# First experts in units of 256 rows of one expert, with weights copied to a fixed place

## The diff under test

The unit of work becomes 256 rows of one expert: N / 256 + 8 - 1 = 23 units take the place of 39 tiles in 20 turns. Each unit has one expert, so VectorE copies both its weights and both its biases to a fixed place two units ahead, and ScalarE copies none. The up matmuls have 256 columns. The bias of the hidden layer is added within ScalarE's relu, in four activations of 256 columns that read PSUM; VectorE's addition falls away. The up results of a unit fill two banks, in turns two pairs of banks. The rows of a unit come in one DMA of 132 KB, and the padding written behind each expert's rows has 256 rows. In the plan that VectorE computes before the stage, tables of 39 x 8 become 23 x 8. The last block of a loop may be shorter than the others.

```diff
-TILES0 = N // P + E
-SLOTS0 = N + P
-NO_TILE = E * SLOTS0 // P
-TURNS2 = TILES0 // 2
+W = 2 * P
+TURNS2 = N // W + E - 1
+SLOTS0 = N + W
+NO_PAIR = E * SLOTS0 // W
...
-        w1, gotT = places(km_b1[:], [E * H], [2, P])
+        w1, gotT = places(km_b1[:], [E * H], [2, W])
         w2, = places(prod[:], [E * HC, D])
         b1 = sb("b1", [P, E * HC])
-        w1_now, = places(dft[:], [2, 2, H])
+        w1_now, w2_now, b1_now, b2_now = places(dft[:], [2, H], [2, HC, D], [2, HC], [2, D])
         b2, = places(acc[:], [E * D])
         plan_a, plan, y, wkv = places(
-            kspec[:], [TILES0, E], [3, TILES0], [RING4, 2, D], [GB, D])
-        hid, hidT = places(eo[:], [2, H], [2, HC, P])
+            kspec[:], [TURNS2, E], [3, TURNS2], [RING4, 2, D], [GB, D])
+        hidT, = places(eo[:], [2, HC, W])
         counts = sb("counts", [P, 2, E])
         tiles_i = sb("tiles_i", [P, 2, E], I32)
         tiles = sb("tiles", [P, 3, E])
-        expert_of = sb("expert_of", [P, TILES0])
-        experts_of = sb("experts_of", [P, TURNS2], I32)
...
-                wait(sp, s["rows_t2"], (j - 3) * 2)
+                wait(sp, s["rows_t2"], j - 3)
                 wait(sp, s["back2"], j - 3)
-                for u in range(2):
-                    column = sp.value_load(column_of[0:1, ds(j * 2 + u, 1)], min_val=0, max_val=NO_TILE)
-                    sp.dma_start(rows2[:, slot, u, :], x1_slots[ds(column * P, P), :]) \
-                        .then_inc(s["row2" + "abcd"[slot]], 16)
+                column = sp.value_load(column_of[0:1, ds(j, 1)], min_val=0, max_val=NO_PAIR)
+                sp.dma_start(rows2[:, slot], x1_slots[ds(column * W, W), :].rearrange("(p u) c -> p u c", u=2)) \
+                    .then_inc(s["row2" + "abcd"[slot]], 16)
 
...
-            sp.dma_start(x1_slots[NO_TILE * P:, :], no_rows[:]).then_inc(s["st_pad"], 16)
+            def no_pair(start):
+
+                sp.dma_start(x1_slots[ds(start, W), :].rearrange("(u p) c -> p u c", u=2),
+                             no_rows[:].unsqueeze(1).to_broadcast([P, 2, ROW])).then_inc(s["st_pad"], 16)
+
+            no_pair(NO_PAIR * W)
             sp.wait_ge(s["plan2"], 2)
             for e in range(E):
-                last = sp.value_load(tiles_i[0:1, 0, e:e + 1], min_val=P - 1, max_val=N + P - 1)
-                sp.dma_start(x1_slots[ds(last + (e * SLOTS0 - P + 1), P), :], no_rows[:]).then_inc(s["st_pad"], 16)
+                last = sp.value_load(tiles_i[0:1, 0, e:e + 1], min_val=W - 1, max_val=N + W - 1)
+                no_pair(last + (e * SLOTS0 - W + 1))
...
             def row_transposes2(i, q, ahead):
 
-                j, slot = i * 4 + q + ahead, (q + ahead) % 4
-                pe.wait_ge(s["row2" + "abcd"[slot]], (i + (q + ahead) // 4 + 1) * 32)
+                j, slot, a = i * 4 + q + ahead, (q + ahead) % 4, (q + ahead) % 2
+                pe.wait_ge(s["row2" + "abcd"[slot]], (i + (q + ahead) // 4 + 1) * 16)
+                wait(pe, s["x2"], j - 1)
                 for u in range(2):
-                    wait(pe, s["x2"], j * 2 + u - 1)
-                    nc.tensor.transpose(bank[6 + u][:, 0:P], rows2[:, slot, u, 0:D], ident[:]) \
-                        .then_inc(s["rows_t2"], 1)
-
-            def up2(j, a, u):
-                pe.wait_ge(s["x2"], j * 2 + u + 1)
-                pe.wait_ge(s[("w_in2a", "w_in2b")[u]], j + 1)
-                wait(pe, s["hid2"], j * 2 + u - 1)
+                    ins = nc.tensor.transpose(bank[6 + a][:, u * P:(u + 1) * P], rows2[:, slot, u, 0:D], ident[:])
+                ins.then_inc(s["rows_t2"], 1)
+
+            def up2(j, a):
+                pe.wait_ge(s["x2"], j + 1)
+                pe.wait_ge(s["w_up2"], j * 2 + 1)
                 for c in range(HC):
-                    ins = nc.tensor.matmul(bank[u][:, c * P:(c + 1) * P], w1_now[:, a, u, c * P:(c + 1) * P], gotT[:, u, :],
-                                           start=True, stop=True)
-                ins.then_inc(s["up2"], 1)
-
-            def down2(j, u, e):
-                pe.wait_ge(s["relu2"], j * 2 + u + 1)
-                wait(pe, s["y2"], j * 2 + u - 1)
+                    if c % 2 == 0:
+                        wait(pe, s["relu2"], j * 2 - 3 + c // 2)
+                    ins = nc.tensor.matmul(bank[4 * a + c // 2][:, (c % 2) * W:(c % 2 + 1) * W],
+                                           w1_now[:, a, c * P:(c + 1) * P], gotT[:, a, :], start=True, stop=True)
+                    if c % 2 == 1:
+                        ins.then_inc(s["up2"], 1)
+
+            def down2(j, a, k):
+                pe.wait_ge(s["relu2"], j * 2 + 2)
+                pe.wait_ge(s["w_down2"], j * 2 + 1)
+                wait(pe, s["y2"], j * 2 + k - 1)
                 for c in range(HC):
-                    ins = nc.tensor.matmul(bank[4 + u][:, 0:D], hidT[:, u, c, :],
-                                           w2[:, ds(e * HC + c, 1), :].rearrange("p a d -> p (a d)"),
-                                           start=(c == 0), stop=(c == HC - 1))
+                    ins = nc.tensor.matmul(bank[2 + k][:, 0:D], hidT[:, a, c, k * P:(k + 1) * P],
+                                           w2_now[:, a, c, :], start=(c == 0), stop=(c == HC - 1))
                 ins.then_inc(s["down2"], 1)
 
             def turn2(i, q, left):
                 j = i * 4 + q
-                e = experts(pe, j)
                 if left >= 1:
-                    for u in tiles_in(j + 1):
-                        up2(j + 1, (q + 1) % 2, u)
-                down2(j, 0, e[0])
+                    up2(j + 1, (q + 1) % 2)
+                down2(j, q % 2, 0)
                 if left >= 2:
                     row_transposes2(i, q, 2)
-                for u in tiles_in(j)[1:]:
-                    down2(j, u, e[u])
+                down2(j, q % 2, 1)
 
             row_transposes2(0, 0, 0)
-            for u in range(2):
-                up2(0, 0, u)
+            up2(0, 0)
             row_transposes2(0, 0, 1)
             blocks(pe, TURNS2, 4, turn2)
...
-            def hidden2(j, u, e):
-                v.wait_ge(s["up2"], j * 2 + u + 1)
-                wait(v, s["relu2"], j * 2 + u - 1)
-                nc.vector.tensor_tensor(hid[:, u, :].rearrange("p (c t) -> p c t", c=HC),
-                                        bank[u][:].rearrange("p (c t) -> p c t", c=HC),
-                                        b1[:, ds(e * HC, HC)].unsqueeze(2).to_broadcast([P, HC, P]), ALU.add) \
-                    .then_inc(s["hid2"], 1)
-
-            held = {}
-
-            def weights2(j, a):
-                e = experts(v, j)[0]
-                wait(v, s["up2"], (j - 2) * 2 + 1)
-                nc.vector.tensor_copy(w1_now[:, a, 0, :], w1[:, ds(e * H, H)]).then_inc(s["w_in2a"], 1)
+            def expert_at(j):
+                return v.value_load(expert_of[0:1, ds(j, 1)], min_val=0, max_val=E - 1)
+
+            def up_weights2(j, a, e):
+
+                wait(v, s["up2"], j * 2 - 2)
+                nc.vector.tensor_copy(w1_now[:, a, :], w1[:, ds(e * H, H)]).then_inc(s["w_up2"], 1)
+                wait(v, s["relu2"], j * 2 - 2)
+                nc.vector.tensor_copy(b1_now[:, a, :], b1[:, ds(e * HC, HC)]).then_inc(s["w_up2"], 1)
+
+            def down_weights2(j, a, e):
+
+                wait(v, s["down2"], j * 2 - 2)
+                nc.vector.tensor_copy(w2_now[:, a], w2[:, ds(e * HC, HC), :]).then_inc(s["w_down2"], 1)
+                wait(v, s["y2"], j * 2 - 2)
+                nc.vector.tensor_copy(b2_now[:, a, :], b2[:, ds(e * D, D)]).then_inc(s["w_down2"], 1)
 
             def turn2(i, q, left):
                 j, a, k = i * 4 + q, q % 2, i * 2 + q // 2
-                e = held[q] if q else experts(v, j)
-                if left >= 1:
-                    held[q + 1] = experts(v, j + 1)
-                    for u in tiles_in(j + 1):
-                        hidden2(j + 1, u, held[q + 1][u])
                 if left >= 2:
-                    weights2(j + 2, a)
+                    e = expert_at(j + 2)
+                    up_weights2(j + 2, a, e)
                 wait(v, s[("scat2a", "scat2b")[a]], k * 32)
-                v.wait_ge(s["row2" + "abcd"[q]], (i + 1) * 32)
+                v.wait_ge(s["row2" + "abcd"[q]], (i + 1) * 16)
                 nc.vector.tensor_copy(back[:, q, :], ids2[:, q, :]).then_inc(s["back2"], 1)
-                for u in tiles_in(j):
+                v.wait_ge(s["w_down2"], j * 2 + 2)
+                for u in range(2):
                     v.wait_ge(s["down2"], j * 2 + u + 1)
-                    nc.vector.tensor_tensor(y[:, a, u, :], bank[4 + u][:, 0:D], b2[:, ds(e[u] * D, D)], ALU.add) \
+                    nc.vector.tensor_tensor(y[:, a, u, :], bank[2 + u][:, 0:D], b2_now[:, a, :], ALU.add) \
                         .then_inc(s["y2"], 1)
+                if left >= 2:
+                    down_weights2(j + 2, a, e)
 
             for j in range(2):
-                weights2(j, j)
-            first = experts(v, 0)
```

(123 more changed lines are left out.)

## The computation

```python
logits = xf @ gate_w.T + gate_b
top1 = jnp.argmax(logits, axis=-1)
out = jnp.zeros_like(xf)
for e in range(n_experts):
    h = jax.nn.relu(xf @ w1[e].T + b1[e])
    y = h @ w2[e].T + b2[e]
    out = out + jnp.where((top1 == e)[:, None], y, jnp.zeros((), y.dtype))
```

## Where the time went without the edit

| what | value |
|---|---|
| median of three runs | 698.82 us (698.54 to 700.19) |
| the profiled execution's own time | 701.03 us |
| its span | 699.3 us |
| TensorE busy, matmuls | 521.5 us (75%) |
| VectorE, ScalarE, GpSimd busy | 338.7, 278.9, 316.4 us |
| granted TensorE clock, mean | 0.868 |
| first experts: first transpose starts | 258.93 us |
| first experts: last down matmuls end | 348.68 us |
| 300 to 350 us: TensorE busy, granted clock | 44.94 us, 1.00 |

### One profiled run, no edit

One profiled execution on the slowest core, in us unless ns is written; L12 is line 12 of the kernel. 1 busy time (PEld: TensorE's weight loads), 2 busy tenths in 40 slices (PEclk: granted clock), 3 DMA queues, 4 the chain that ended last, 5 costly groups with the idle time before them and its releaser, 6 DMA issues.

```text
span 699.3 us, 10995 instructions
## 1 busy us (share of the span) xinstructions
PE 521.5 (75%) x2974; PEld 424.4 (61%) x2975; DVE 338.7 (48%) x1064; ACT 278.9 (40%) x683; POOL 316.4 (45%) x342
## 2 busy tenths in 40 slices
PE   4989998989969419988916967742089999999800
PEld 2734756637648318888814756542079999999800
DVE  2227287585565525544536788762023333333236
ACT  2423254334001104444426578752034444444407
POOL 2217254474563432344330036767614555555545
PEclk9989999998989659999977877965579999999955
DMA  8699900000013121221121001111134434434175
GB/s 314 234 303 341 364 5 1 15 15 30 25 49 127 47 82 47 58 57 49 43 71 57 1 21 43 48 44 50 54 97 138 140 116 140 130 103 122 44 215 153
DMA packets 62398, 69.83 MB, mean 100 GB/s; under 512 B 7520, under 2 KB 55402, under 8 KB 61458
## 3 DMA queue, kind: packets, MB, share of 16 engines
q1 hardware_dynamic: 55442, 56.57, 26.4%
q0 software_dynamic: 6912, 12.75, 5.5%
HBM read 38.85 MB, written 32.00 MB: 101 GB/s over the span
## 4 chain that ended last, share of the span: by engine, by line
PE 58%; issue 12%; DVE 11%; POOL 9%; ACT 5%; DMA 4%; SPq 1%; POOLq 0%; DVEq 0%; ACTq 0%
PE bank L782 10%; PE bank L791 10%; PE bank L650 6%; PE bank L516 6%; PE bank L658 5%; PE bank L497 4%; PE bank L707 2%; PE bank L600 2%; POOL x_slots L1526 2%; POOL second L1606 2%; PE bank L469 2%; DVE acc L826 2%; DVE prod L838 2%; PE bank L472 1%; PE bank L732 1%
## 5 line engine op out<-in xcount | busy, mean ns | idle before, releaser
L1580 POOL DMA_INDIRECT back<-kspec,back x119 | 116.3, 978 | 147.3 <-DVE kspec L1030 57.1
L791 PE MATMUL bank<-spec,folded 128*128 128x128 f32 x640 | 83.9, 275 | 0.0
L791 PEld LDWEIGHTS bank<-spec,folded 128*128 128x128 f32 x640 | 80.6, 192 | 2.0
L782 PE MATMUL bank<-km_b,spec 128*128 128x256 f32 x320 | 78.0, 388 | 1.1 <-ACT km_b L1440 1.1
L1200 DVE TENSOR_SCALAR kspec<-bank,gated 128x128 f32<-128x128 f32 x80 | 28.1, 351 | 102.7 <-PE bank L791 102.7
L1446 ACT ACTIVATE folded<-bank 128x512 f32<-128x512 f32 x80 | 47.8, 597 | 62.6 <-PE bank L782 62.6
L516 PE MATMUL bank<-dft,spec 128*128 128x256 f32 x256 | 61.5, 394 | 8.0 <-POOL spec L1497 7.8
L1606 POOL DMA_INDIRECT first<-dft,pos x32 | 31.3, 980 | 73.1 <-DVE res_rows L1161 63.7
L782 PEld LDWEIGHTS bank<-km_b,spec 128*128 128x128 f32 x320 | 58.8, 194 | 8.5 <-issue 0.9
L497 PE MATMUL bank<-eo,dft 128*128 128x512 f32 x128 | 60.7, 620 | 2.8 <-DVE conv L850 2.1
L516 PEld LDWEIGHTS bank<-dft,spec 128*128 128x128 f32 x256 | 49.6, 199 | 18.5 <-POOL spec L1497 8.6
(11 more groups left out here) (196 smaller groups left out, 940.8 us busy)
## 6 DMA issues: line engine op xcount, KB each, us to landing
second<-blank SPq DMA_DIRECT2D x1, 5280.0 KB, 24.2
first<-blank SPq DMA_DIRECT2D x1, 5280.0 KB, 39.3
gated<-first SPq DMA_DIRECT2D x40, 132.0 KB, 2.1
xs<-second SPq DMA_DIRECT2D x40, 132.0 KB, 2.2
back<-blank SPq DMA_DIRECT2D x1, 4096.0 KB, 32.8
zs<-back SPq DMA_DIRECT2D x6, 512.0 KB, 7.1
gated<-x_slots SPq DMA_DIRECT2D x40, 66.0 KB, 1.9
km_b<-in_kernel_dft SPq DMA_DIRECT2D x3, 768.0 KB, 9.3
```

The costliest lines, as they stand in the source:

```text
L782: ins = nc.tensor.matmul(bank[4 * a + c // 2][:, (c % 2) * 2 * P:(c % 2 + 1) * 2 * P], fc[:, u, c * P:(c + 1) * P], pairT[:, a, :], start= ...
L791: ins = nc.tensor.matmul(bank[2 + k][:, 0:D], hid1[:, a, c, k * P:(k + 1) * P], proj[:, u, c, :], start=(c == 0), stop=(c == HC - 1))
L1580: nc.gpsimd.indirect_dma_start(out=dst, out_offset=bass.IndirectOffsetOnAxis(ap=back[:, q, u:u + 1], axis=0), in_=y[:, buffer, u, :], in_o ...
```

## Forecast, written ahead of the run

TensorE was taken to bound the first experts' stage: 23 units x 3.85 = 88.6 us against 19.5 pairs x 4.7 = 91.7 us, about 3 us less, with about 1 us perhaps given back. Forecast 696.5 us, range 690 to 703 us.

## Timing with the edit

The changed kernel takes 693.68 us (median of seven runs, 692.83 to 695.49), the kernel before 698.20 us over seven runs. The profiled execution took 693.21 us, with a span of 691.4 us.

A forecast was written before the change was run, and what follows sets the result against it.

The forecast's parts named there:

- That TensorE bounds the stage, and that all of it is on the path: Stage of the first experts: TensorE sets the pace, about 4.7 us per two-tile turn, and any saving counts in full.
- That the gap per turn is ScalarE's copy: Before the second up group of each old turn: TensorE waits 0.46 us for ScalarE's copy of the second tile's weights.
- a rest of a few tenths in the old turn: Old two-tile turn of about 4.7 us: a few tenths spread between the matmul groups and transposes, besides the 0.46 us gap.
- That wider up matmuls save 0.3 to 0.5 us per unit: Up matmuls of a unit: eight of 256 columns cost 1.76 to 1.95 us in place of 2.26.
- That the stage shrinks by 3 us: Stage of the first experts: 23 units x 3.85 = 88.6 us against 19.5 pairs x 4.7 = 91.7 us.
- That pads and one more scatter give back about 1 us: Around the stage: larger pads before it and one more scatter behind it may cost about 1 us.
- The way to the slower side: ScalarE's activations hold back the next transposed rows: Each unit: up matmuls wait 0.4 us, unit 4.25 us, kernel 705 us; slower by over 0.3% had chance 0.24.

## Review

### Why the prediction was right in sum, and two of its terms were not

The prediction was 696.5 us (690 to 703), faster with a chance of 0.48; measured were 693.7 us. It put the gain at 2.3 us, and 4.3 us were measured. The main cause of the gain is the one it named. In the kernel before, TensorE waited in each turn for a copy of the second tile's weights, which stood last in ScalarE's order, and the change takes that copy from ScalarE and gives it to VectorE. Moving this copy alone to the front of ScalarE's turn in the kernel before brought 698.2 us down to 685.5 us, and putting it back on ScalarE in the changed kernel brought 693.7 us up to 715.3 us. The change keeps only 4.3 us because it pays for the closed wait with more work: 23 units of 256 rows where 19.5 pairs of tiles had done, 3.5 units more. With the wait gone and the tiles left alone, TensorE was busy 80.9 us in the stage, in the changed kernel 89.4 us.

- **That TensorE bounds the stage, and that all of it is on the path.** Right. With four blank units added the kernel took 710.75 us, 3.95 us for each by the ratios.
- **That the gap per turn is ScalarE's copy.** Right in cause, too small in size. It was put at 0.46 us, read from the chain of waits, where a group of matmuls lasts until its last result. From start to start the second group of up matmuls came 1.59 us after the first (296.62 and 298.21 us), while eight of them take 0.94 us in a stream: the wait is 0.65 us. A further 0.17 us stood before the first group of each turn; no run separates its cause. With the copy moved to the front, a turn took 3.9 to 4.1 us, and 4.2 to 4.3 us twice, where it had taken about 4.7, and the stage was 12.0 us shorter (93.70 to 81.70 us). The prediction also named a rest of a few tenths in the old turn, but its terms add up to the 4.72 us without it.
- **That wider up matmuls save 0.3 to 0.5 us per unit.** This step failed. It compared 2 x 1.13 = 2.26 us for the two old groups with 1.76 to 1.95 us for the new one. But 0.19 us of each 1.13 is the latency of a matmul, which shows once per wait and is overlapped in a stream. Without the wait, the old sixteen instructions take 1.88 us, against 1.80 us for eight wide ones; in the changed kernel with up matmuls of 128 columns a unit took 3.89 us in place of 3.83. Nearly all that was put down to the width belonged to the wait. The forecast didn't hang on this split: it set 4.7 us, read whole from the old turn, against a new unit added up from its own terms, 3.85 us (measured: 3.73 to 3.83 us).
- **That the stage shrinks by 3 us.** It shrank by 2.87 us in the two traces (93.70 to 90.83 us), and this closeness is in part luck. Both of the prediction's stages, 91.7 and 88.6 us, are 2 us too short: it left out the start of the stage, where the granted clock is 0.50 and TensorE waits for the first copies, and the two errors cancelled. And the start varies: from the first transpose to the first down matmuls the changed kernel's trace took 7.61 us, while three other traces with the same order of work there took 9.86 to 9.88 us. With such a start the stage would have shrunk by about 0.6 us.
- **That pads and one more scatter give back about 1 us.** Partly. From the last down matmul to the last landed scatter it takes 0.7 us more, as GpSimd needs 1.28 us per scatter and the last unit has two. The larger pads cost nothing that shows: the two traces are 0.8 us apart at 224 us and still when the scatters into the slots have landed. What the prediction left out is that a unit's rows come in one transfer, so the stage starts 1.0 us sooner after these scatters (2.97 us in place of 3.95).
- **The way to the slower side: ScalarE's activations hold back the next transposed rows.** It didn't happen once the stage was under way. Four activations span 1.70 us and the copy behind them ends at 300.44 us, 0.25 us before TensorE starts the next up group at 300.69. Only before the second up group of the stage, at 262.81 us, did TensorE stand idle for 0.97 us for such a copy. The margin is thin: with one copy of 0.62 us more on ScalarE, a wait was there and the kernel 20.5 us slower.

The Trainium skill has the rule behind the failed step, on the page TensorE: Matmul & The Clock Gate, under "Step-by-step: what each phase is for": the drain of one matmul overlaps the fill of the next, so that a stream costs little more than its columns while an isolated matmul shows its whole latency. The traces agree: the profile gives each 128-column instruction 275 ns, and they issue 0.89 / 8 = 111 ns apart. The same page of the Trainium skill says, under "Architectural detail: the array is 16x 32x32, not 1x 128x128", that ScalarE works its queue strictly in order; by that rule a copy at the end of a turn is late with all that stands ahead of it. The two runs that moved the copy agree, -13 us and +20.5 us.

### What to carry to other kernels

When an engine that sets the pace shows a gap of a few tenths of a microsecond, measure it from start to start against the same group without a wait; the gap and the latency shown once per wait go together. Then look at the engine that it waits for, and in that engine's own order for an idle stretch ahead of the late instruction: here one line moved, and it gave three times what the larger rewrite gave. A fixed number of larger units is paid for in full, blank ones too, so weigh the count of units before the price of each.

### What the runs showed of the hardware

- A group of eight float32 up matmuls of 128 columns spans 0.94 us in a stream (half of 1.88 us) and 1.13 us from its start to its last result when it begins after a wait; for eight of 256 columns it is 1.80 against 1.99 us. The same 664 instructions counted as 84.8 us busy with waits between them and 80.9 us without, so a busy time grows with the number of waits.
- Sixteen matmul instructions of 128 columns took only 0.06 us longer than eight of 256 columns (1.87 and 1.81 us) at the 2.4 GHz level, although they load twice as many weights: in that unit the weight loads stayed hidden behind the matmuls.
- Loading an expert's number and address into registers left ScalarE idle for 0.34 us between two copies when it stood directly ahead of the second one.
- The first two up groups behind a stretch with a granted clock of 0.50 (235 to 258 us) took 3.32 and 1.99 us in one execution of the changed kernel's instructions and 3.80 and 3.78 us in another: 2.3 us of the stage depend on when the clock goes from its 1.2 to its 2.4 GHz level. Of four traces with the changed kernel's order of work at the start, one had the short start and three the long one.
